# Two transformer blocks on eight cores: load order and queues, epsilon on VectorE, and the last MLP group in fp32

## The diff under test

Loads: `k0` and `v0` go from ScalarE's queue into SyncE's line behind `q`, cut to the 96 rows that hold data; `vec` goes to ScalarE's queue; the context is loaded once (64 rows) and not twice, and its transpose is repeated by the copy that drains it. A partition now holds two neighbouring rows of x, so one piece of a transfer is 2 KB in place of 1 KB; the output is stored by the same mapping. Epsilon is added on VectorE, in one instruction per tile after the variance. The subtraction and scaling of norm `a1` is done by ScalarE with a shift (-mean * rstd) that VectorE prepares. The last group of the last MLP (m = 7) is no longer split: per query tile one fp32 product, into an accumulator of its own bank, so that tile 0 is drained for itself. All four engines' orders of steps are changed.

```diff
-FIRST = ("x0", "ctx", "vec", "k0", "q", "v0", "x1", "proj", "w1_2", "rows", "w1_0", "w2", "w1_3", "w1", "w1_1",
+FIRST = ("x0", "ctx", "vec", "q", "k0", "v0", "x1", "proj", "w1_2", "rows", "w1_0", "w2", "w1_3", "w1", "w1_1",
          "w1_6", "w1_4", "w1_5")
+LZ_BY_ACT = ['a1']
-BY_ACT_QUEUE = ("ctx", "k0", "v0")
+BY_ACT_QUEUE = ("ctx", "vec")
...
                         sp.dma_start(xs[:, T * g:T * g + T, :], x[g * Q:g * Q + Q, :].rearrange(
-                            "(t p) d -> p t d", p=128)).then_inc(S(f"{what}_loaded"), 16)
+                            "(p t) d -> p t d", t=T)).then_inc(S(f"{what}_loaded"), 16)
...
-                        o, n = OFF0[what], W0[what][0] * W0[what][1]
-                        sp.dma_start(w0[:, o:o + n], w0_in[:, o:o + n]).then_inc(S(f"{what}_loaded"), 16)
+                        o, n, p_ = OFF0[what], W0[what][0] * W0[what][1], CK if what in ("k0", "v0") else 128
+                        sp.dma_start(w0[0:p_, o:o + n], w0_in[0:p_, o:o + n]).then_inc(S(f"{what}_loaded"), 16)
...
-            for i in range(2):
-                act.dma_start(ctx_rows[i * NK:i * NK + NK, :], ctx_in).then_inc(S("ctx_loaded"), 16)
-            for what in ("k0", "v0"):
-                o, n = OFF0[what], W0[what][0] * W0[what][1]
-                act.dma_start(w0[0:CK, o:o + n], w0_in[0:CK, o:o + n]).then_inc(S(f"{what}_loaded"), 16)
+            act.dma_start(ctx_rows[:], ctx_in).then_inc(S("ctx_loaded"), 16)
+            act.dma_start(vec[:], vec_in).then_inc(S("vec_loaded"), 16)
...
-            def power(ready, n, var, eps, out_):
-                pool.wait_ge(ready, n)
-                nc.gpsimd.tensor_scalar(eps, var, EPS, 1.0, ALU.add, ALU.mult).then_inc(S("vareps"), 1)
-                steps[0] += 1
-                pool.wait_ge(S("vareps"), steps[0])
-                return nc.gpsimd.tensor_tensor(out_, eps, half[:, 0:eps.shape[1]], ALU.pow)
+            def power(out_, var):
+                return nc.gpsimd.tensor_tensor(out_, var, half[0:var.shape[0], 0:var.shape[1]], ALU.pow)
...
                     nc.vector.bn_aggr(meanvar[b][:, t, :], six[b][:, t, :]).then_inc(S(f"mean{b}"), 1)
+                    dve.wait_ge(S(f"mean{b}"), T * k + t + 1)
+                    nc.vector.tensor_scalar(vareps[b][:, t:t + 1], meanvar[b][:, t, 1:2], EPS, None, ALU.add).then_inc(
+                        S(f"vareps{b}"), 1)
+                elif name == "lm":
...
+                    nc.vector.scalar_tensor_tensor(out=shift[b][:, at_], in0=meanvar[b][:, at_, 0], scalar=-1.0,
+                                                   in1=rstd[b][:, at_], op0=ALU.mult, op1=ALU.mult).then_inc(
+                        S(f"shift{b}"), len(tiles))
...
+                elif name == "lz":
...
+                        nc.scalar.activation(rowz[n, b][:, t, :], xs[:, T * b + t, :], ACT.Identity, bias=shift[b][:, t:t + 1],
+                                             scale=rstd[b][:, t:t + 1]).then_inc(S(f"rowz{b}"), 1)
...
+                elif name == "last1":
+                    t, acc = int(rest[0]), ("acc1", 0)
+                    drained(pe, (f"mlp1:{M - 1}", 0))
+                    nc.tensor.matmul(bank(acc)[:, t, 0:D], hid1[:, M - 1, t * 128:t * 128 + 128],
+                                     weight("ff2", M - 1, 0, D), start=False, stop=True,
+                                     skip_group_check=True).then_inc(done(acc) if t else S("acc1_first"), 1)
...
-                    for t in range(T):
-                        nc.vector.scalar_tensor_tensor(out=xs[:, t, :], in0=o[:, t * D:t * D + D], scalar=prods[:, 2:3],
-                                                       in1=xs[:, t, :], op0=ALU.mult, op1=ALU.add).then_inc(S("x_out"), 1)
+                    if t:
+                        o = filled(dve, acc)
+                    else:
+                        dve.wait_ge(S("acc1_first"), 1)
+                        o = bank(acc)
+                    nc.vector.scalar_tensor_tensor(out=xs[:, t, :], in0=o[:, t, 0:D], scalar=prods[:, 2:3],
+                                                   in1=xs[:, t, :], op0=ALU.mult, op1=ALU.add).then_inc(S("x_out"), 1)
```

More of the change, by code:

```diff
@@ L206, in graph @@
     loaded, before = {}, []
-    at = [11.5]
+    at = [11.9]
     def load(name, kb):
@@ L213, in load @@
         before.append(loaded[name])
-    sizes = {"x0": 256, "vec": 20, "q": 256, "ctx": 98, "k0": 192, "v0": 192, "x1": 256, "proj": 256, "rows": 640, "w1": 1024,
+    sizes = {"x0": 256, "vec": 20, "q": 256, "ctx": 49, "k0": 192, "v0": 192, "x1": 256, "proj": 256, "rows": 640, "w1": 1024,
              "w2": 1024}
@@ L279, in norm @@
     def norm(n, b, deps, split=False):
-        low = []
+        low, zs = [], []
         last_c = len(sets(n)) - 1
@@ L292, in norm @@
             add(POOL_, f"ln:{n}:{c}", b, 1.0, [(DVE_, f"ln:{n}:{t}", b) for t in tiles], behind=following(POOL_, f"ln:{n}:{{}}"))
-            add(DVE_, f"lz:{n}:{c}", b, 0.33 * len(tiles), [(POOL_, f"ln:{n}:{c}", b)], behind=following(DVE_, f"lz:{n}:{{}}"))
-            add(POOL_, f"lb:{n}:{c}", b, len(tiles) * pool_us(D), [(DVE_, f"lz:{n}:{last_c}", b), loaded["rows"]] +
+            if n in LZ_BY_ACT:
+                add(DVE_, f"lm:{n}:{c}", b, 0.08, [(POOL_, f"ln:{n}:{c}", b)], behind=following(DVE_, f"lm:{n}:{{}}"))
+                zs.append(add(ACT_, f"lz:{n}:{c}", b, len(tiles) * act_us(D, 2) + 0.045 * (len(tiles) - 1), [(DVE_, f"lm:{n}:{c}", b)],
+                              behind=following(ACT_, f"lz:{n}:{{}}")))
+            else:
+                zs.append(add(DVE_, f"lz:{n}:{c}", b, 0.33 * len(tiles), [(POOL_, f"ln:{n}:{c}", b)],
+                              behind=following(DVE_, f"lz:{n}:{{}}")))
+            add(POOL_, f"lb:{n}:{c}", b, len(tiles) * pool_us(D), [(ACT_ if n in LZ_BY_ACT else DVE_, f"lz:{n}:{last_c}", b), loaded["rows"]] +
                 ([(DVE_, f"ll:{n}:{last_c}:0", b)] if split else []), behind=following(POOL_, f"lb:{n}:{{}}"))
             st = f"lt:{n}:{c}"
-            add(PE, st, b, F * len(tiles) * TR, [(DVE_, f"lz:{n}:{c}", b)], claim=pair(st, b))
+            add(PE, st, b, F * len(tiles) * TR, [zs[c]], claim=pair(st, b))
             both = halves(st, b, act_us(w, 2), dve_us(w) + 0.12, [(PE, st, b), loaded["vec"]])
@@ L423, in mlp1 @@
             add(DVE_, st, 0, dve_us(Q), [(ACT_, st, 0)], free=[(st, 0)])
+            if m == M - 1:
+                for t in range(T):
+                    add(PE, f"last1:{t}", 0, F4, [(DVE_, st, 0), (PE, f"down1:{m - 1}", 0)] + ([(PE, "last1:0", 0)] if t else []))
+                break
             add(ACT_, f"hid:{m}", 0, act_us(Q) + 0.045, [(DVE_, st, 0)])
@@ L426, in mlp1 @@
             add(PE, f"down1:{m}", 0, 2 * F2, [(DVE_, f"hid:{m}", 0), weights("ff2")] +
[L427 to L430, removed]
+                ([(PE, f"down1:{m - 1}", 0)] if m else []), claim=[] if m else pair("acc1", 0))
+        for t in range(T):
+            add(DVE_, f"acc1:{t}", 0, dve_us(D), [(PE, f"last1:{t}", 0), (POOL_, f"lb:b3:{set_of('b3', t)}", 0)],
+                free=pair("acc1", 0), behind=[(DVE_, "acc1:0", 0)] if t else [])
+        add(SP_, "store", 0, 0.1, [(DVE_, f"acc1:{T - 1}", 0)])
     add(ACT_, "table:start", 0, 2.4)
@@ new lines @@
+        kq:xa:0:1:0 neg:xa:0 q:xa:0' exp:xa:0:0:0 kq:xa:1:0:0 exp:xa:0:1:0 max:xa:1:0' exp:xa:1:0:0 max:xa:0:0'
+        kq:xa:1:1:0 exp:xa:1:1:0 max:xa:0:1' max:xa:1:1' val:xa:0:0 val:xa:1:0 kq:xa:0:1:0' neg:xa:0' out1:xa:0
+        kq:xa:0:0:0' out1:xa:1 exp:xa:0:0:0' exp:xa:0:1:0' kq:xa:1:0:0' exp:xa:1:0:0' kq:xa:1:1:0' exp:xa:1:1:0' out2:xa:0
+        val:xa:0:0' val:xa:1:0' out3:xa:0 out3:xa:1 out1:xa:1' out1:xa:0' out2:xa:0' lt:a3:0 ext:0 out3:xa:1' out3:xa:0'
+        mlp0:0 spread:0 mlp0:2 mlp0:1 mlp0:5 mlp0:3 mlp0:4 lt:a3:0' mlp0:6 down0:0 down0:1 down0:2 mlp0:7 mlp0:0' mlp0:6'
@@ new lines @@
+        mlp0:2' mlp0:1' down0:3 down0:4 mlp0:3' down0:5 down0:6 down0:7 mlp0:5' mlp0:7' mlp0:4' down0:0' down0:1' down0:2'
+        down0:3' lt:b1:0 down0:4' down0:5' ext:1 down0:6' spread:1 down0:7' k:sa:1 k:sa:3 k:sa:2 q:sa:1 k:sa:0 q:sa:0
+        q:sa:2 max:sa:0:1:0 q:sa:3 max:sa:0:0:0 lt:b1:0' max:sa:0:0:1 v:sa max:sa:0:1:1 max:sa:0:2:0 cv:xb max:sa:0:2:1
+        k:sa:0' max:sa:0:3:0 k:sa:3' max:sa:0:3:1 k:sa:2' max:sa:1:0:1 k:sa:1' max:sa:1:0:0 v:sa' ck:xb neg:sa:0
+        max:sa:1:1:1 max:sa:1:1:0 exp:sa:0:0 exp:sa:0:1 exp:sa:0:2 exp:sa:0:3 neg:sa:1 max:sa:1:2:1 val:sa:0:0 exp:sa:1:0
@@ L491 @@
+        exp:xb:0:1:0 kq:xb:1:0:0 exp:xb:1:0:0 neg:xb:1 kq:xb:0:0:1 val:xb:0:0 val:xb:1:0 exp:xb:0:0:1 kq:xb:1:0:1
+        exp:xb:1:0:1 kq:xb:0:1:1 exp:xb:0:1:1 kq:xb:1:1:1 exp:xb:1:1:1 out1:xb:0 val:xb:0:1 val:xb:1:1 out2:xb:0 out1:xb:1
+        out3:xb:0 out2:xb:1 out3:xb:1 lt:b3:0 lt:b3:1 mlp1:0 mlp1:1 mlp1:4 mlp1:3 mlp1:2 mlp1:6 mlp1:5 mlp1:7 down1:0
+        down1:1 down1:2 down1:3 down1:4 down1:5 down1:6 last1:0 last1:1
     """,
     ACT_: """
```

(64 more changed lines are left out.)

104 lines of the change are left out of this document (40 added, 64 removed).

## What the kernel has to compute

```python
def block0(x, y):                                  # 16 heads of 16
    q = ln(x, 1) @ Wq;  k, v = split(ln(y, 2) @ Wkv)
    x = x + softmax(q k^T / 4) v @ Wproj + bproj
    return x + gelu(ln(x, 3) @ W1 + b1) @ W2 + b2  # 256 -> 1024 -> 256

def block1(x, ctx):                                # every weight through fq
    xn = ln(x, 1)
    x = attn(xn, xn, q1, k1, v1, o1) + x           # self-attention, 512 keys
    x = attn(ln(x, 2), ctx, q2, k2, v2, o2) + x    # cross-attention, 64 keys
    h, gate = split(ln(x, 3) @ fq(ff1).T + ff1_b)  # 256 -> 2 x 1024
    return x + (h * gelu(gate)) @ fq(ff2).T + ff2_b

def ln(x): return (x - mean) * rsqrt(var + 1e-5) * g + b
```

## The kernel as it stood

| | |
|---|---|
| time, median of 3 | 156.16 us (155.72 to 157.09) |
| profiled execution | 155.57 us, span 153.8 us (cores 152.6 to 153.8) |
| TensorE busy | 146.1 us (95%), fillers included |
| VectorE, ScalarE, GpSimd busy | 115.2, 97.7, 69.7 us |
| chain that ended last | PE 69%, POOL 11%, DVE 8%, DMA 6% |
| granted TensorE clock | 1.0 in every 4 us slice but the last |

### One profiled run, no edit

One profiled execution on the slowest core, in us unless ns is written; L12 is line 12 of the kernel. 1 busy time (PEld: TensorE's weight loads), 2 busy tenths in 40 slices (PEclk: granted clock), 3 DMA queues, 4 the chain that ended last, 5 costly groups with the idle time before them and its releaser, 6 DMA issues.

```text
span 153.8 us, 3589 instructions; the slowest of 8 cores (152.6 to 153.8 us)
## 1 busy us (share of the span) xinstructions
PE 146.1 (95%) x1300; PEld 123.1 (80%) x1300; DVE 115.2 (75%) x259; ACT 97.7 (64%) x185; POOL 69.7 (45%) x132
## 2 busy tenths in 40 slices
PE   5989999999999999999999989999999999999990
PEld 5978576877899998899888876565688878889990
DVE  5658979999999998969999998971056752772772
ACT  2131159981786859999998999999811266434840
POOL 7302425495498989966777800000003960127000
PEclk9999999999999999999999999999999999999999
DMA  4899999971000000000000000000000000000002
GB/s 129 134 281 311 322 316 321 335 292 60 4 2 0 0 0 4 0 0 4 0 2 0 4 0 0 2 4 0 4 0 0 0 4 0 4 0 0 0 4 70
DMA packets 3105, 10.05 MB, mean 65 GB/s; under 512 B 464, under 2 KB 1360, under 8 KB 2448
## 3 DMA queue, kind: packets, MB, share of 16 engines
q1 hardware_dynamic: 2704, 9.33, 18.8%
q10 hardware_dynamic: 384, 0.49, 2.1%
HBM read 9.56 MB, written 0.26 MB: 64 GB/s over the span
## 4 chain that ended last, share of the span: by engine, by line
PE 69%; POOL 11%; DVE 8%; DMA 6%; issue 2%; ACTq 1%; ACT 1%; DVEq 0%; POOLq 0%
PE banks L1060 22%; PE banks L1070 7%; DMA w<-in_w_dram 6%; PE banks L1244 5%; POOL hid_lo L997 5%; PE banks L1231 5%; PE banks L1165 4%; PE banks L1206 4%; PE banks L1178 4%; PE banks L1310 3%; PE banks L1334 3%; PE banks L1119 3%; PE banks L1259 2%; PE banks L1269 2%; PE banks L1278 2%
## 5 line engine op out<-in xcount | busy, mean ns | idle before, releaser
L1070 PE MATMUL banks<-ident 128*128 128x128 f32 x174 | 27.5, 302 | 1.6 <-POOL ident L941 1.6
L1070 PEld LDWEIGHTS banks<-ident 128*128 128x128 f32 x174 | 24.3, 211 | 3.6 <-POOL ident L941 1.6
L952 POOL TENSOR_SCALAR vareps<-meanvar 128x2 f32<-128x2 f32 (+1 forms) x10 | 2.0, 197 | 43.9 <-DVE meanvar L1586 43.6
L1630 DVE TENSOR_REDUCE negmax_of<-banks 128x4 f32<-128x1024 f32 x16 | 19.2, 1221 | 0.5 <-PE banks L1165 0.2
L983 POOL TENSOR_TENSOR xs<-xs,rows 128x256 f32<-128x256 f32 x16 | 11.6, 741 | 11.7 <-DVE lo_b L1604 4.6
L1476 ACT ACTIVATE probs<-banks 128x1024 f32<-128x1024 f32 x16 | 15.6, 1026 | 0.4 <-PE banks L1206 0.2
L1741 DVE TENSOR_REDUCE ext<-raw 128x1 f32<-128x512 f32 (+1 forms) x20 | 13.2, 671 | 0.9 <-DMA raw<-in_w_dram 0.9
L991 POOL TENSOR_TENSOR w_lo<-w,w_hi 128x512 fp32r<-128x512 f32 x8 | 10.1, 1281 | 6.8 <-ACT w_hi L1363 6.8
L1739 DVE TENSOR_REDUCE ext<-raw 128x1 f32<-128x512 f32 (+1 forms) x20 | 12.9, 670 | 0.0
L997 POOL TENSOR_TENSOR hid_lo<-hid,hid_hi 128x256 fp32r<-128x256 f32 x16 | 11.5, 750 | 0.0
L1453 ACT ACTIVATE lev_kv<-raw,qs 128x512 int16<-128x512 f32 x12 | 8.4, 717 | 2.1 <-POOL qs L1053 2.0
(11 more groups left out here) (222 smaller groups left out, 423.7 us busy)
## 6 DMA issues: line engine op xcount, KB each, us to landing
raw<-in_w_dram SPq DMA_DIRECT2D x3, 1024.0 KB, 24.3
raw<-in_w_dram SPq DMA_DIRECT2D x4, 512.0 KB, 15.6
w<-in_w_dram SPq DMA_DIRECT2D x2, 1024.0 KB, 16.7
rows<-in_rows_dram SPq DMA_DIRECT2D x1, 640.0 KB, 13.7
xs<-in_x_dram SPq DMA_DIRECT2D x2, 256.0 KB, 6.8
w<-in_w_dram SPq DMA_DIRECT2D x2, 256.0 KB, 6.8
w<-in_w_dram ACTq DMA_DIRECT2D x2, 192.0 KB, 9.0
out_dram<-xs SPq DMA_DIRECT2D x2, 128.0 KB, 2.2
```

Source lines behind the costliest of these rows:

```text
L1070: nc.tensor.matmul(o[:, 0:WARM_N], ident[:], ident[:, 0:WARM_N], start=True, stop=True)
L1630: nc.vector.tensor_reduce(negmax_of[:, g, t, 4 * qd:4 * qd + 4].rearrange("p (h par) -> p par h", par=2), o.rearrange("p par (h k) -> p pa ...
```

## Timing with the edit

Run time went up by 3.4%.

| | before | after |
|---|---|---|
| time, median (lowest to highest) | 156.49 us (155.72 to 157.09), 4 runs | 161.95 us (161.07 to 162.36), 4 runs |
| ratio, 95% interval | | 1.0345 (1.0279 to 1.0411) |
| profiled execution | 155.57 us, span 153.8 us | 162.01 us, span 160.2 us |

The kernel is slower by 5.5 us. 154.0 us was predicted, 152.2 to 156.0 as the range.

A forecast was written before the change was run, and what follows sets the result against it. It took the kernel for one dependent stream that TensorE carries almost without visible waits. Start 1.5 us, epsilon 0.6 us and tail zero gave 2.1 us off 156.16, so 154.0 us, range 152.2 to 156.0.

The forecast's parts named there:

- epsilon on VectorE: Four normalisations on the path: adding epsilon on VectorE, not GpSimd, was to save about 0.15 us each, 0.6 us.
- the tail: Last MLP group, TensorE the limit: fp32 products cost 0.5 us, one final addition behind TensorE returns 0.44 us; sum zero.
- half a microsecond either way: All engines: the searched orders of steps could move the time by half a microsecond in either direction.
- The forecast of the other side: New GpSimd orders or added VectorE steps put waits before the MLP: 157.7 us; slower by over 1% had 0.08.
- should carry through: From the first products to 58 us: their start 1.5 us earlier, at about 9.3 us, was to persist along the chain.
- not loads: From the first products to 58 us: the chain was said to be products, VectorE and GpSimd work.
- counted as equal: At the start: ScalarE's subtraction and scaling for the normalised rows was taken to last as long as before.

## Looking back

### Why the change made it slower, and which steps of the forecast failed

The change was forecast to save 2.1 us: 1.5 us from loads that let the first products begin earlier, 0.6 us from epsilon on VectorE, nothing at the tail, and half a microsecond either way for the searched orders.

**The main cause.** The time rose from 156.49 to 161.95 us because the new order on GpSimd puts six instructions directly behind the power of norm b1: four subtractions and two bias additions, 4.2 us without a gap. VectorE starts the subtraction and scaling of that norm 0.09 us after the first of them, and its first instruction ends only when they are through: two instructions that took 1.62 us before take 4.56 us on seven of eight cores. On the slowest core TensorE waits 3.5 us for them, its clock falls to half, 1.2 of 2.4 GHz, and from 65.7 to about 71 us products go at that pace, 11 in 2 us where 19 go at full clock. It was shown from three sides. With nothing but one integer conversion moved back between the power and the subtractions, VectorE took 1.42 us and the kernel 156.34 us: the whole 5.6 us were gone. With GpSimd made to wait for VectorE it took 0.74 us, and the kernel 157.35 us. With VectorE's delay left in but TensorE kept busy over it, the clock stayed whole and the kernel took 159.53 us. So of 5.6 us about 3.2 us are the wait and 2.4 us the half clock behind it, on the slowest core; on four others the half clock lasted half as long and cost about 1.5 us. That epsilon on VectorE or the earlier start brings the collision about is ruled out: with all four engines' orders put back and the rest of the change left in, VectorE's two instructions took 1.48 to 1.54 us.

The Trainium skill bears on it, in "SBUF — State Buffer", section "Who interferes with whom": VectorE and GpSimd share a pair of ports; where VectorE works in a mode that uses two ports, whoever issues first gets the pair for the whole instruction, and the other blocks fully. By the same section tensor_scalar, the instruction here, can enter such a mode if its operands meet conditions; no run here shows which mode it took. By that rule VectorE's first instruction would lose the rest of one GpSimd instruction, by an estimate at most 0.7 us, as the four subtractions took 2.81 us. The trace agrees that VectorE is held up beside GpSimd, but here its first instruction took 4.23 us, until the sixth of GpSimd's was through, so the measurement decides. What lets VectorE in between two GpSimd instructions is open. On core 5 of the same program, in the same execution, it got in after the first one and took 1.56 us, with the same six behind the power, and that core's span was 155.1 us where the others had 157.7 to 160.2. With the integer conversion ahead it got in on all eight cores. So the order decides it on most cores, and the kind of instruction alone doesn't: core 5 got in with nothing but the same six behind the power.

**The step that failed: "half a microsecond either way" for the orders.** The orders were an error bar in the forecast, with no row behind it, and they were the result: the collision that the new order on GpSimd brings measured 5.6 us. The forecast of the other side did name GpSimd's order and new waits ahead of the MLP, but at 157.7 us, with 0.08 for slower by over 1%; the wait came behind the MLP, through VectorE, and with a slower TensorE after it, which the forecast didn't have. It did not ask which instruction of one engine stands against which of another. That was visible in part: in the trace of before, VectorE's two instructions of norm b1 took 1.62 us beside GpSimd, where the two of norm a1 took 0.74 us alone, and the new order takes the integer conversion away from behind the power.

The orders cost more than the collision. From the self-attention's key products to the last MLP the eight cores took a median of 72.2 us before and with the old orders put back, but 73.3 us with the new orders, with the collision taken out as well. Of this 1.1 us, 0.5 us lie between the key products and the first products with the probabilities, 0.2 us from there to the output products of the self-attention, and 0.5 us between these and those of the cross-attention; 0.1 us comes back behind that. Which instructions cost it is open.

**The step that failed: the start's 1.5 us "should carry through", since the chain to 58 us is "not loads".** The first products did begin 1.4 us earlier by the median of the cores (9.09 against 10.52 us), near the 9.3 us forecast. That is in part luck: 8.60 us for the normalised rows and about another microsecond make 9.6 us and not 9.3, and the rows themselves were ready earlier, at 7.89 us and not 8.60 on the slowest core of each kernel, although ScalarE took 1.09 us for the subtraction and scaling that VectorE had done in 0.74 us and that was counted as equal. Of the 1.4 us 0.9 us was left at the output projection of the first attention and 0.6 us at the first MLP, again by the median. The cores differ, and a load divides them. On cores 3, 5 and 6 ScalarE's first split of the MLP's weights waited 0.55 to 0.77 us for its load, and at the output projection 0.1 to 0.4 us of their lead was left; on the five others it did not wait for a load, and 0.5 to 2.1 us was left. The slowest core, 3, is one of the three: its chain of waits goes through that load until 22.53 us, its lead of 2.0 us over the same core before is down to 0.1 us at the output projection and gone at the first MLP. On the same core before, that split did not wait for a load, and the chain runs over products there. What the five other cores lose between the output projection and the MLP was not taken apart. The loads' change alone made the kernel 1.0 us faster (155.18 us, ratio 0.9935, interval 0.9901 to 0.997), though with first products no earlier than before, at 10.5 us, since TensorE's fillers there were still sized for the old landings.

**Epsilon: the right sign, too large.** From the start of the variance to that of the power 0.55 us passed before and 0.46 us after, at a norm late in the kernel: 0.09 us each and 0.36 us for four, where 0.15 and 0.6 were forecast. VectorE's own addition takes 0.15 us.

**The tail: forecast at zero, in fact half a microsecond less.** From the start of the last MLP to the end of the span the median of the cores went from 15.39 to 14.94 us. TensorE lost 0.31 us there to the fp32 products, where 0.5 us was forecast, and from TensorE's end to the end of the span 3.56 us became 2.80 us. Half of that 0.76 us is the addition that now runs behind TensorE: the last one ends 0.59 us after TensorE and not 0.98, 0.39 us where 0.44 was forecast. The part that was left out is the store, which landed in 1.8 us and not 2.1 to 2.2. The new mapping of the output isn't enough for that: with the loads' change alone, which has the mapping too, it landed in 2.0 to 2.1 us. What makes it faster is open.

Put together, the gains of start, epsilon and tail were real but came to 1.0 us per core with the old orders, not 2.1, and that only on cores that did not start late: with all four engines' orders put back the kernel took 158.07 us, since in each execution one or two cores stood at 156.2 or 156.3 us, and in the one with a trace TensorE was at half pace on such a core until about 17 us. The new orders take the gain back even without the collision (156.34 us, ratio 1.0001), and the collision costs 5.6 us on top.

### What to carry to other kernels

When a diff reorders VectorE or GpSimd, put the two engines' rows side by side for every instruction that another engine waits for, and see whether the new order places an unbroken run on the other one beside it; two instructions that go from 0.74 to 1.62 us beside one run of GpSimd can go to 4.56 us beside another. The cheapest cure here was moving one step, not a wait: making GpSimd wait freed VectorE fully (0.74 us) and still left the kernel 1.0 us slower than moving the conversion, since TensorE then waited 0.92 us for one of the subtractions that were held back. A wait of a few microseconds on TensorE must be priced with the slow products that follow it, here 2.4 us behind a wait of 3.5 us on the slowest core.

### What the runs showed of the hardware

- VectorE can be kept out over a whole run of GpSimd instructions, not only the one that is running: 4.23 us for one instruction of 0.37 us, over six in a row. In the same execution one core of eight was not kept out: its two took 1.56 us.
- GpSimd gives up little: its four subtractions took 2.92 us where VectorE was let in between them and 2.78 to 2.81 us where it was not.
- A wait of TensorE of 3.5 us was followed by the lower clock for about 7 us on the slowest core; on four cores it lasted about half as long. With 3.29 us of fillers in the wait the clock stayed at 1.0.
- Every traced core begins with TensorE at half pace while the clock column of the views shows 1.00. It mostly ended between 4 and 9 us; with the old orders put back one core stayed at it until about 17 us, eight products took 3.73 us in place of 1.95, and the core was about 4 us behind the others. What sets it off was not tried.
- One fp32 multiplication of the identity as a filler is two rows of the trace, about 0.23 us together: 28 took 6.41 us, 14 took 3.29 us.
